# Where a scan block sums, loads and tests its convergence flag, and where it takes the next block's maximum

### What is the reference?

```python
def step(buf, q_i):
    ki = jnp.concatenate([buf, jnp.zeros((B, 1, D), feature.dtype)], axis=1)
    scores = jnp.einsum('bwd,d->bw', q_i[:, None, :] * ki, w2_w) + w2_b[0]
    alpha = jax.nn.softmax(scores, axis=1)
    v_i = jnp.einsum('bwd,bw->bd', ki, alpha)
    new_buf = jnp.concatenate([buf[:, 1:, :], v_i[:, None, :]], axis=1)
    return (new_buf, v_i)
...
_, vs = jax.lax.scan(step, init_buf, qs)
v_local = jnp.concatenate([feature[:, :W, :], jnp.transpose(vs, (1, 0, 2))], axis=1)
y = jnp.tanh(v_local) * feature + feature
return _layer_norm(y, ln_g, ln_b)
...
x = _layernorm(x + attn(x))
x = _layernorm(x + moe_top2_of_8_experts(x))
```

### Which lines change?

TensorE sums the flag's column in front of `old1_scores` and no longer behind it, and loads the flag behind `prep_window`, in front of the second half of `values` and of `first_sweep`; the loop tests the register later. ScalarE loads it in front of `first_weights`. VectorE casts the flag in front of `old1_rows`, loads it behind them, takes the maximum of the next window's scores (moved here from the next block's start), and then makes `first_rows`. The maximum now counts a semaphore of its own, max_got; the one that GpSimd waits for, win_max, is counted behind the loop's test, at the start of the next block, in front of the Asb copy.

```diff
--- before.py
+++ after.py
@@ -222,6 +222,7 @@
             sem(s) for s in ("first_a", "first_b", "first_recip", "x_first", "n_first", "e_first"))
         dif_ready, dmax_got, dmax_ready, flag_psum, flag_ready = (
             sem(s) for s in ("dif_ready", "dmax_got", "dmax_ready", "flag_psum", "flag_ready"))
+        max_got = sem("max_got")
         ct_psum, ct_ready, c_saved = sem("ct_psum"), sem("ct_ready"), sem("c_saved")
         ln_st, ln_ag, ln_ve, ln_rs = ([sem(f"{s}{i}") for i in range(2)] for s in ("ln_st", "ln_ag", "ln_ve", "ln_rs"))
         ln_nm = sem("ln_nm")
@@ -737,10 +738,12 @@
                 if prep:
                     pe.wait_ge(apart_ready, n)
                     first_const()
+                flag_sum(c)
+                if prep:
                     old1_scores(n, 1 - p, c + 1)
-                flag_sum(c)
                 if scanned(n + 2):
                     prep_window(n + 1, p)
+                load_flag(c)
 
             def scan_block(n, p):
 
@@ -750,12 +753,11 @@
                 turn_coefs(p, pe.snap(extra) + (n - 1) * LATER + 1)
                 if row(n, 3):
                     turn_rows(n - 3)
+                pe.reg_mov(left, PAIRS)
                 next_start(n, p, prep, c)
                 values(n - 1, 1 - p, 1)
                 if prep:
                     first_sweep(p, c + 1)
-                pe.reg_mov(left, PAIRS)
-                load_flag(c)
                 with pe.While(lambda: pe.snap(more) >= 1):
                     t1 = pe.snap(extra) + (n - 1) * LATER
                     te1 = pe.snap(extra) + (n - 1) * LATER_E
@@ -1009,9 +1010,10 @@
                 if prep:
                     prep_const(n)
                     old1_weights(checks(act, n, extra) + 1)
-                    first_weights(checks(act, n, extra) + 1)
                 act.reg_mov(left, PAIRS)
                 load_flag(checks(act, n, extra))
+                if prep:
+                    first_weights(checks(act, n, extra) + 1)
                 with act.While(lambda: act.snap(more) >= 1):
                     act.wait_ge(a_psum, act.snap(extra) + (n - 1) * LATER_E + 1)
                     weights(5)
@@ -1020,8 +1022,9 @@
                     act.reg_add(extra, extra, 2)
                     if prep:
                         old1_weights(checks(act, n, extra) + 1)
+                    load_flag(checks(act, n, extra))
+                    if prep:
                         first_weights(checks(act, n, extra) + 1)
-                    load_flag(checks(act, n, extra))
                     act.reg_add(left, left, -1)
                     act.reg_alu(more, more, left, ALU.mult)
 
@@ -1195,21 +1198,35 @@
 
             def prep_max(nb, c):
                 v.wait_ge(win_scored, c)
-                v.tensor_reduce(mx, ps_win_scores, AX.X, ALU.max).then_inc(win_max, 1)
+                v.tensor_reduce(mx, ps_win_scores, AX.X, ALU.max).then_inc(max_got, 1)
+
+            def max_out(c):
+                v.wait_ge(max_got, c)
+                v.sem_inc(win_max, 1)
 
             def prep_shift(nb, q):
                 v.wait_ge(turned_psum, nb)
                 v.tensor_copy(zrow[W:AUG, W:GX], ps_zrow).then_inc(zrow_ready, 1)
                 v.tensor_copy(sblk[q][W:AUG, :], ps_turned).then_inc(turned_kept, 1)
+
+            def next_rows(n, p, prep, c):
+                flag_out(c)
+                if prep:
+                    old1_rows(p, c + 1)
+                load_flag(c)
+                if scanned(n + 2):
+                    prep_max(n + 1, c + 2)
+                if prep:
+                    first_rows(c + 1)
 
             def scan_block(n, p):
                 nb = n - 1
                 prep = scanned(n + 1)
                 t0 = v.snap(extra) + (n - 2) * LATER
                 te = v.snap(extra) + (n - 2) * LATER_E
+                if prep:
+                    max_out(checks(v, n, extra) + 1)
                 v.tensor_copy(Asb[:, AB:ALEN], ps_nb0[:, 0:GX + 1]).then_inc(b_kept, 1)
-                if prep:
-                    prep_max(n, checks(v, n, extra) + 1)
                 for k in range(1, FIXED):
                     if k < FULL:
                         v.wait_ge(a_psum, te + k)
@@ -1231,13 +1248,8 @@
                         ln_stats(n - 2, 0, y)
                 c = checks(v, n, extra)
                 compare(c, p)
-                if prep:
-                    old1_rows(p, c + 1)
-                flag_out(c)
-                if prep:
-                    first_rows(c + 1)
                 v.reg_mov(left, PAIRS)
-                load_flag(c)
+                next_rows(n, p, prep, c)
                 with v.While(lambda: v.snap(more) >= 1):
                     t1 = v.snap(extra) + (n - 1) * LATER
                     if prep:
@@ -1253,20 +1265,17 @@
                     v.reg_add(extra, extra, 2)
                     c = checks(v, n, extra)
                     compare(c, p)
-                    if prep:
-                        old1_rows(p, c + 1)
-                    flag_out(c)
-                    if prep:
-                        first_rows(c + 1)
-                    load_flag(c)
+                    next_rows(n, p, prep, c)
                     v.reg_add(left, left, -1)
                     v.reg_alu(more, more, left, ALU.mult)
 
             v.wait_ge(ld_init, 16 * 5)
             v.wait_ge(x_kept, NG)
             prep_max(1, 1)
+            max_out(1)
             prep_shift(1, 0)
             old1_rows(1, 1)
+            prep_max(2, 2)
             first_rows(1)
             for n in range(2, 4):
                 scan_block(n, n % 2)
```

### Where does the old version spend its time?

One profiled execution on the slowest core, in us unless ns is written; L12 is line 12 of the kernel. 1 busy time (PEld: TensorE's weight loads), 2 busy tenths in 40 slices (PEclk: granted clock), 3 DMA queues, 4 the chain that ended last, 5 costly groups with the idle time before them and its releaser, 6 DMA issues.

```text
span 2099.9 us, 39879 instructions
## 1 busy us (share of the span) xinstructions
PE 1636.2 (78%) x11971; PEld 1366.3 (65%) x11971; DVE 1053.4 (50%) x3167; ACT 647.4 (31%) x1571; POOL 738.4 (35%) x1170
## 2 busy tenths in 40 slices
PE   5589888888888888887397999999999999990000
PEld 4477777777777777775256878787878888880000
DVE  2233444444444444444694554545455445545665
ACT  2422233333333333333003443444443434430000
POOL 1122344444444444445005231313223231106876
PEclk9876999999999899998598999999999999995555
DMA  5410000000000000000001121221212121106444
GB/s 133 126 37 1 10 10 10 10 10 10 10 10 10 10 10 10 10 10 11 10 2 48 46 86 43 80 70 61 82 41 81 51 91 41 41 21 190 124 133 123
DMA packets 81657, 100.40 MB, mean 48 GB/s; under 512 B 16985, under 2 KB 71074, under 8 KB 81442
## 3 DMA queue, kind: packets, MB, share of 16 engines
q1 hardware_dynamic: 69282, 65.75, 10.0%
q0 software_dynamic: 12288, 33.57, 5.5%
HBM read 65.74 MB, written 33.56 MB: 47 GB/s over the span
## 4 chain that ended last, share of the span: by engine, by line
PE 65%; issue 13%; POOL 10%; DVE 7%; ACT 2%; DVEq 2%; DMA 1%; ACTq 0%; POOLq 0%; SPq 0%
PE bank L510 62%; POOL wbuf L488 5%; ACT h_high L1072 1%; DVE h_low L1408 1%; POOL shift_b L407 1%; POOL Dn L409 1%; PE bank L579 1%; PE bank L681 1%; DVEq L1193 1%; POOL col L405 1%; DVE w_low L1396 1%; PE bank L860 1%; ACT arena L922 1%; DVE col L1198 1%; DVE Asb L1210 1%
## 5 line engine op out<-in xcount | busy, mean ns | idle before, releaser
L510 PE MATMUL bank<-w_both,h_high 128*128 128x512 f32 x1024 | 371.4, 404 | 26.2 <-DVE h_low L1408 14.0
L1077 ACT ACTIVATE arena<-bank,b1T 128x512 f32<-128x512 f32 x256 | 176.6, 690 | 547.1 <-PE bank L510 547.1
L463 POOL DMA_INDIRECT stage<-x_rows,slot_token x128 | 138.2, 1080 | 516.7 <-PE bank L860 386.2
L1408 DVE TENSOR_TENSOR h_low<-arena,h_high 128x512 fp32r<-128x512 f32 x256 | 198.0, 785 | 233.9 <-ACT h_high L1072 233.7
L510 PE MATMUL bank<-w_both,h_low 128*128 128x256 f32 x1024 | 290.1, 283 | 0.0
L510 PEld LDWEIGHTS bank<-w_both,h_high 128*128 128x128 f32 x1024 | 195.7, 191 | 76.1 <-DVE h_low L1408 19.1
L510 PE MATMUL bank<-dT_high,w_high 128*128 128x512 f32 x512 | 200.6, 392 | 5.6 <-POOL w_both L456 3.4
L510 PE MATMUL bank<-dT_high,w_low 128*128 128x512 f32 x512 | 200.6, 392 | 0.0
L510 PE MATMUL bank<-dT_low,w_high 128*128 128x512 f32 x512 | 200.3, 391 | 0.0
L510 PEld LDWEIGHTS bank<-w_both,h_low 128*128 128x128 f32 x1024 | 197.2, 193 | 0.0
L974 ACT ACTIVATE Ein<-bank,col 128x128 f32<-128x128 f32 x260 | 95.7, 368 | 301.4 <-DVE col L1158 297.4
(11 more groups left out here) (178 smaller groups left out, 2996.3 us busy)
## 6 DMA issues: line engine op xcount, KB each, us to landing
wbuf<-in_L_ffn_w SPq DMA_DIRECT2D x16, 1024.0 KB, 8.0
expert_out<-orow SPq DMA_DIRECT2D x32, 512.0 KB, 2.9
stage<-in_L_attn_feature SPq DMA_DIRECT2D x64, 128.0 KB, 2.5
x_rows<-xs SPq DMA_DIRECT2D x16, 512.0 KB
out<-stage SPq DMA_DIRECT2D x64, 128.0 KB, 2.6
xs<-x_rows SPq DMA_DIRECT2D x8, 512.0 KB, 8.2
stage<-x_rows,slot_token POOLq DMA_INDIRECT x128, 2.8
wbuf<-expert_out,slot_get POOLq DMA_INDIRECT x128, 2.9
```

What stands on the lines that cost most here:

```text
L463: pool.indirect_dma_start(stage[j % 2][:, t, :], None, x1d, bass.IndirectOffsetOnAxis(ap=slot_token[:, n:n + 1], axis=0), bounds_check=NT ...
L510: return pe.matmul(o, l, r, start=start, stop=stop, **kw)
L1077: act.activation(h_raw[:, m, :], ps_h[m % len(ps_h)][:], ACT.Relu, bias=b1T[:, bass.ds(e, 1), m:m + 1].rearrange("p o m -> p (o m)")).then ...
L1408: v.tensor_tensor(h_low[:, m, :], h_raw[:, m, :], h_high[:, m, :].bitcast(F32), ALU.subtract).then_inc(h_ready, 1)
```

### How long did it take before?

| | us |
|---|---|
| time, median of 3 runs | 2090.19 (2089.02 to 2090.45) |
| the profiled execution, its own time | 2101.76 |
| its span | 2099.9 |
| the scan, from 100 to 970 us of the span: length | 870.00 |
| TensorE busy in it | 743.99 |
| VectorE busy in it | 410.52 |
| ScalarE busy in it | 278.04 |
| GpSimd busy in it | 345.68 |
| granted clock of TensorE in it | 0.95 |
| the experts, from 1040 to 1900 us: TensorE busy of 860.00 | 809.65 |

### What was predicted before the run?

The scan, 62 serial blocks of 13.4 us, was taken as bound by VectorE's stretch between blocks, where TensorE waits for GpSimd. Saving 0.9 less 0.17, about 0.73 us per block, times 62 gives 45 us: 2045 us, range 2032 to 2068.

### Faster or slower?

The edit saved 0.72% of the run time.

The changed kernel takes 2077.09 us (median of 10 runs, 2068.93 to 2083.87), the kernel before 2090.32 us on the same terms: ratio 0.9928, 95% interval 0.9911 to 0.9944. It is faster by 0.7%, 13 us by the medians (12 to 19 us by the interval), where 45 us were forecast; 2077 lies outside the range of 2032 to 2068.

A forecast was written before the change was run, and what follows sets the result against it.

The forecast's parts named there:

- the loop boundary on VectorE bounds the block: Between two scan blocks: TensorE waits for GpSimd's small tiles behind VectorE's work, in 55 blocks, 56.4 us in all.
- 0.9 us would be saved there: VectorE, first sweep's rows to GpSimd: flag load (0.31 us), Asb copy (0.26), maximum (0.23) and gaps leave; GpSimd starts 0.9 earlier.
- TensorE's pause at the block's start: TensorE, block start: the 0.76 us pause shrinks by about 0.3 us as its load moves, adding nothing to the gain.
- the flag's product delays the sweep by 0.15 to 0.2 us: TensorE, before the key scores: the product (0.19 us) makes scores, R rows and first sweep 0.15 to 0.2 us later.
- TensorE's load hides in the wait for the rows: TensorE, before the first sweep: its load of about 0.3 us should mostly hide in the wait for R (0.20 us).
- VectorE's load and maximum hide while TensorE does the first sweep: VectorE, before the scaled rows: window scores are there long before, so the maximum (0.23 us) can run during the sweep.
- a way to the other side: Before the first sweep or its rows: loads, cast and maximum paid in full, about 1.0 us against 0.9; 2096 us; slower 0.04.

### Why the forecast of 45 us was three times too large

**The main cause.** The change puts two things in front of the first sweep on TensorE, the flag's product (ahead of the key scores) and the flag's load (ahead of the values), and they delay that sweep in every block. With both put back, and VectorE's load and maximum left where the change has them, the kernel took 2039.2 us (ratio to before 0.9755, interval 0.9724 to 0.9787) against 2077.09 us (0.9928) for the whole change: these two moves on TensorE (with VectorE's cast of the flag, which went along with the product) cost 36 to 38 us by ratio and by time, of a gain of about 51 us that the rest of the change makes. By blocks it is the same: 12.98 less 12.40 us, times 62, is 36 us.

**That the loop boundary on VectorE bounds the block: right; that 0.9 us would be saved there: right partly by luck.** The forecast was that load, copy and maximum lie between the first sweep's rows and GpSimd, on the path. From these rows to GpSimd's first operation it took 1.63 and 2.11 us in alternate blocks before and 0.81 and 1.33 us after: 0.80 us saved. Two errors offset each other in it. With the maximum alone moved, so that copy and maximum leave the path, GpSimd started only 0.25 us earlier, where their rows and gaps had been added up to about 0.59 us: the signal that replaces them needs register instructions of its own, about 0.3 us. Moving VectorE's load as well brought a further 0.55 us in a normal block, where 0.36 had been counted, as more than its own 0.31 us left the path with it. GpSimd's three operations got 0.09 us shorter on average, which was not forecast. TensorE's pause at the block's start fell from 0.76 us (0.34 in every other block) to almost nothing, by more than the 0.3 us forecast. As forecast this brought no gain: with the load put back the pause of 0.76 us was there again, and the blocks were shorter.

**That the flag's product delays the sweep by 0.15 to 0.2 us: too small.** It was sized at the product's own duration, 0.19 us. The rows that the sweep waits for moved from 1.73 to 2.02 us behind the compare (VectorE's operation that opens the convergence test at the end of a block), 0.29 us. The product starts 1.15 us behind the compare, 0.10 us later than the key scores did when they went first; the key scores follow it by 0.12 us; and from their start to the R rows it takes 0.07 us more. Why the product starts those 0.10 us late was not tried. VectorE's cast, which the change puts ahead of these rows, is not the reason: the copy that makes the rows follows an idle time of 0.50 us that TensorE ended.

**That TensorE's load hides in the wait for the rows: this step failed.** The wait of 0.20 us in the profile before was a wait of the sweep alone. The load was put ahead of the values as well, and in the traces no matmul behind it starts until it is done: the values began 0.33 us behind the start of the window scores (0.13 before) and the sweep 0.36 us behind the end of its rows, which was 0.14 us. With the load alone put back the scaled rows that the sweep yields start 3.15 us behind the compare and not 3.37, so it costs 0.22 us in a normal block. The load was also priced as one number, about 0.3 us. In every fourth block, where a 512 KB store runs, it is 0.9 to 1.08 us, and the rows start at about 3.97 us or later; without it in front they start at 3.43 us. The profile before already had it: the same load's longest time there was 0.825 us, at a place where it did no harm. The Trainium skill, "DMA: Bandwidth & Descriptors", section "Latency and other measured facts", gives `tensor_load` a floor of about 600 ns; this case's runs differ, with a median of 0.30 us and about 1 us beside a store.

**That VectorE's load and maximum hide while TensorE does the first sweep: right in three blocks of four, missed in the fourth.** With only these two left in front, the scaled rows start 2.87 us behind the compare in a normal block, 0.01 us later than before. In every fourth block VectorE's load is stretched by the same store to about 0.86 us, and the rows start at 3.43 us, 0.57 us late. That is 0.14 us a block on average, a term that the forecast put at nothing.

**The sum.** Forecast: 0.9 less 0.17, 0.73 us a block. Measured: 0.80 saved, 0.66 given back (0.51 in three blocks of four and 1.11 in the fourth, on average), 0.09 from GpSimd: 0.23 us a block, 14 us in 62 blocks. The place of the gain was right; the term of what is given back was four times larger than forecast. The forecast had named a way to the other side, in which everything moved forward is paid in full (1.0 us): two thirds of that came true, 0.51 us of it by TensorE's load and product and 0.14 by VectorE's load in the fourth blocks. With only VectorE's and ScalarE's load and the maximum left in front the time is 2039.2 us, near the 2045 us forecast for the whole. A block took 13.21 us before and not 13.4, which entered no term.

**What each piece is worth.** The maximum alone, with the flag as before, took 2065.59 us (0.9865): 12.82 us a block. Moving the loads of VectorE and ScalarE to the front as well makes 12.40 us, 26 us in all; the two loads were not tried apart. Of the cost of the two moves on TensorE the blocks give 22 us to the load and 14 to the product, the scan's length 18 and 22, the times 12 and 26; their sum, 36 to 40 us, is settled, the split is not.

### What carries over to other kernels?

A load of a register that is moved ahead stalls what stands behind it on its engine, not the instruction that one had in mind: ask of each engine by itself whether the time ahead of the load or behind it is the free one. Here it was worth moving on VectorE and harmful on TensorE, in one and the same change. Before pricing an instruction by one row, look at the longest of its kind, and at what else ran then; a wait that hides it in one block may not in the fourth.

### What did the runs show of the hardware that was not expected?

- A register load of one flag from SBUF takes 0.28 to 0.31 us (median) on three engines, and 0.56 to 1.08 us while a 512 KB store from SBUF to memory runs (in the changed kernel 0.74 to 1.08). Without stores in the scan none of TensorE's 68 loads took longer than 0.5 us, and the kernel took 2065.29 us and not 2077.09.
- TensorE's matmuls behind such a load stood still until it was done (0.80 us idle behind a load of 1.08 us), though nothing of theirs depends on it. The Trainium skill, "PSUM — Partial Sum Buffer", section "Engine vs sequencer instructions", tells apart instructions for an engine's datapath and those that its sequencer runs itself; this trace puts the load on TensorE's sequencer queue, and the idle time before the next matmul is "issue".
- VectorE started the reciprocal 0.14 us behind the start of a maximum of 0.23 us, so the two overlapped. Adding up durations had priced load and maximum in front of it at 0.2 us; the scaled rows came only 0.01 us later, as the reciprocal came just 0.09 us later.
- The granted clock stood at 0.50 (1.2 GHz) for 3.4 us, once for 6.8 us, in five blocks of the changed kernel's profile (counted from the seventh on), and each of them took 0.9 to 2.4 us longer. All five had a store in them, and the clock fell within 2 us of the idle time of 0.62 to 0.80 us in which TensorE waited for its load. With the stores behind the scan no block from the seventh on had a low clock; with TensorE's load behind the first sweep four had, all of them without a store. What makes it fall stays open.
